# In a 16-layer selective-scan tower, TensorE's sum of states is placed directly behind the drive of the same slot

### Which function is being tuned?

```python
def mamba_layer(x, p):                       # x: tokens x 192; I = 384, N = 16, R = 48
    h = rmsnorm(x, nw)
    u, z = split(h @ in_w.T)                 # in-projection
    u = silu(causal_conv(u, cw, cb))         # four taps along the sequence
    dt_r, Bm, Cm = split(u @ xp_w.T)         # x-projection
    dt = softplus(dt_r @ dtw.T + dtb)        # dt-projection
    A = -exp(a_log)
    # for each t:  hs = exp(dt*A) * hs + (dt*u) * B ;  y = sum over n of hs * C
    y = selective_scan(u, dt, A, Bm, Cm, dp)
    y = y * silu(z)
    return x + y @ ow.T                      # out-projection
```

### What was edited?

In all slots but 2, 10 and 18 the call of `sum_states` moves from the end of the slot to the place directly behind the drive, ahead of the projections and transposes of the slot. Slots 2, 10 and 18 (the first sum of a third of a step) keep it at the end. The instructions, their number and their semaphores stay the same; only TensorE's program order differs.

```diff
                     if j + 1 < SLOTS:
                         drive(g, j + 1)
                     elif front:
                         drive(f, 0)
+                    if j >= 2 and j not in (2, 10, 18):
+                        sum_states(g, j - 2)
+                    elif j < 2 and not first:
+                        sum_states(b, SLOTS + j - 2)
                     if j == 3 and not first:
                         y_back(b, 2)
...
                     if front and j >= 21:
                         turn_dtu(f, j - 21, norm)
-                    if j >= 2:
+                    if j in (2, 10, 18):
                         sum_states(g, j - 2)
-                    elif not first:
-                        sum_states(b, SLOTS + j - 2)
```

### Where does the old version spend its time?

One profiled execution on the slowest core, in us unless ns is written; L12 is line 12 of the kernel. 1 busy time (PEld: TensorE's weight loads), 2 busy tenths in 40 slices (PEclk: granted clock), 3 DMA queues, 4 the chain that ended last, 5 costly groups with the idle time before them and its releaser, 6 DMA issues.

```text
span 12810.4 us, 204354 instructions
## 1 busy us (share of the span) xinstructions
PE 11177.2 (87%) x64152; PEld 6811.9 (53%) x64240; DVE 10340.8 (81%) x8535; ACT 9758.6 (76%) x20515; POOL 9562.7 (75%) x4813
## 2 busy tenths in 40 slices
PE   4999999999999999999999999999999999766657
PEld 2555555555555555555555555555555555422212
DVE  6888888888888888888888888888888888666666
ACT  5887888788878887888888887888788878555545
POOL 5888888888888888888888888888888888500000
PEclk7999999999999999999999999999999999878878
DMA  2111111111111111111111111111111111100000
GB/s 61 54 53 46 57 55 53 45 57 55 53 45 54 58 51 49 52 57 51 50 52 57 55 48 50 57 55 48 50 54 58 48 50 54 40 12 12 13 13 11
DMA packets 591676, 605.75 MB, mean 47 GB/s; under 512 B 47729, under 2 KB 580898, under 8 KB 590242
## 3 DMA queue, kind: packets, MB, share of 16 engines
q1 hardware_dynamic: 587554, 585.62, 14.2%
q0 software_dynamic: 3072, 6.30, 0.2%
HBM read 568.73 MB, written 10.49 MB: 45 GB/s over the span
## 4 chain that ended last, share of the span: by engine, by line
POOL 38%; issue 22%; PE 22%; DVE 13%; ACT 3%; POOLq 1%; DVEq 0%; DMA 0%; SPq 0%; ACTq 0%; another core or an unknown queue 0%
POOL state L538 30%; DVE state L965 5%; PE b_bank L1275 5%; PE y_bank L1288 4%; POOL exp_t L563 3%; POOL xn_rs L529 2%; POOL dt_w L552 2%; PE y_bank L1407 2%; DVE u_buf L928 1%; PE c_bank L1320 1%; POOL gated L545 1%; PE k_bank L1228 1%; PE f_bank L1220 1%; DVE u_buf L936 1%; ACT d_b L872 1%
## 5 line engine op out<-in xcount | busy, mean ns | idle before, releaser
L538 POOL TENSOR_TENSOR state<-state,c_bc 128x1024 f32<-128x1024 f32 x3072 | 7639.7, 2490 | 1410.3 <-DVE state L965 1393.9
L965 DVE TENSOR_TENSOR_SCAN state<-decay,b_bank 128x1024 f32<-128x1024 f32 x3072 | 6990.4, 2279 | 1709.4 <-PE b_bank L1275 1658.4
L706 ACT ACTIVATE decay<-dt_w,ea 128x508 f32<-128x508 f32 x6144 | 4025.3, 708 | 230.2 <-DVE state L965 194.7
L1275 PE MATMUL b_bank<-d_b,dtu_t 64*128 64x256 f32 x24576 | 3562.8, 409 | 385.7 <-DVE state L965 159.5
L1288 PEld LDWEIGHTS y_bank<-ident,state 128*128 128x128 f32 x24576 | 2840.4, 143 | 1254.7 <-issue 1123.5
L1288 PE MATMUL y_bank<-ident,state 128*128 128x128 f32 x24576 | 3317.3, 279 | 8.9 <-POOL state L538 7.9
L1275 PEld LDWEIGHTS b_bank<-d_b,dtu_t 64*128 64x128 f32 x24576 | 2165.2, 190 | 1089.0 <-issue 668.3
L719 ACT ACTIVATE d_b<-id,bt 128x64 f32<-128x64 f32 x8192 | 2054.8, 335 | 0.0
L1220 PE MATMUL f_bank<-xn_rs,win 96*128 96x512 f32 x1536 | 894.8, 711 | 142.8 <-POOL xn_rs L529 138.6
L1320 PE MATMUL c_bank<-gated,wbk 128*96 128x512 f32 x1536 | 722.5, 606 | 3.1 <-POOL gated L545 2.2
L647 ACT ACTIVATE exp_t<-u_buf 128x512 f32<-128x512 f32 x384 | 239.3, 623 | 637.2 <-DVE u_buf L928 637.2
(11 more groups left out here) (224 smaller groups left out, 11286.1 us busy)
## 6 DMA issues: line engine op xcount, KB each, us to landing
c_bc<-c_scratch SPq DMA_DIRECT2D x1024, 512.0 KB, 3.6
win<-in_w_in_dram SPq DMA_DIRECT2D x16, 576.8 KB, 4.3
c_scratch<-bct SPq DMA_DIRECT2D x512, 8.0 KB, 1.5
wbk<-in_w_back_dram SPq DMA_DIRECT2D x16, 288.0 KB, 4.2
xn_rs<-dt_w SPq DMA_DIRECT2D x32, 128.0 KB, 2.2
xn_rs<-state SPq DMA_DIRECT2D x32, 128.0 KB, 2.3
xn_rs<-win SPq DMA_DIRECT2D x32, 128.0 KB, 2.3
h_scratch<-c_bc SPq DMA_DIRECT2D x4, 768.0 KB, 3.4
```

The source lines that it names most:

```text
L538: pool.tensor_tensor(s_j, s_j, c_bc[:, QN * q:QN * q + QN, 2 * S * pr:2 * S * (pr + 1)].rearrange("p n (b t) -> p b n t", b=2), ALU.mult). ...
L706: act.activation(decay[:, grp % 3, :, n, 1:S], nd[:, :, 1:S], ACT.Exp, scale=ea[:, a:a + 1]).then_inc(decay_full, 1)
L965: dve.tensor_tensor_scan(state[:, j % RS, :, :, :].rearrange("p a n t -> p (a n t)"), decay[:, j // 2 % 3, 2 * pr:2 * pr + 2, :, :].rearra ...
L1275: ins = pe.matmul(out_v, dtu_t[rows, i, 2 * pr + h, :], d_b[rows, pr, h, QN * q:QN * q + QN, :], start=True, stop=True)
```

### How long did it take before?

| | before |
|---|---|
| median of 3 runs | 12817.39 us (12814.03 to 12825.59) |
| profiled execution, its own time | 12812.37 us |
| its span in the trace | 12810.4 us |
| busy: TensorE matmul, VectorE, ScalarE, GpSimd | 87%, 81%, 76%, 75% |
| from 5000 to 7000 us: the same four, busy us of 2000 | 1848, 1688, 1616, 1743 |
| granted TensorE clock in that stretch | 0.98 |

### Faster or slower?

Change in run time: +1.0%.

The changed kernel takes 12942.92 us (median of 4 runs, 12937.85 to 12947.68) against 12815.71 us before: a ratio of 1.0104, 95% interval 1.0085 to 1.0122. It is 127 us slower, about 1.0 us in each of the 128 steps.

A forecast was written before the change was run, and what follows sets the result against it. TensorE's work was taken as unchanged, with gain only where it waits at a projection while a ready sum stands behind. The square sum's loss cancels the gain of slots 21 to 23; 12817 - 65 gives about 12750 us, range 12680 to 12830.

The forecast's parts named there:

- projections come 1.04 us later within their slot: In slots with the moved sum, projections were put 1.04 us later, set against the gain; no net loss was counted.
- most results have slots of slack: Results that hang on the later projections were claimed to have whole slots to spare, so their lateness was priced at nothing.
- the square sum of slot 15: ScalarE already waits 0.95 us for it, then is busy up to its copy; taken to cancel what slots 21 to 23 give.
- is busy throughout that stretch and sets its end: Slots 21 to 23: sums fill shorter TensorE waits for GpSimd, but GpSimd is busy throughout and sets the end.
- The forecast gain: Boundary into the body's second step: the 1.04 us sum fits TensorE's 2.04 us wait; about 63 boundaries, 65 us.
- the loop's return: The body's other boundary: issue costs TensorE 2.94 us and the input is ready by then, so little is gained.
- The boundary that was read: Slot 0 of the body's second step: TensorE waits 2.04 us for GpSimd's scaled input; VectorE's scan idles 3.84 us.
- The strongest way to a slower kernel: ScalarE's lateness of about 1 us reaches the first drive, half a microsecond net per step: 12880 us; slower had chance 0.14.

### Why was the prediction wrong?

The main cause of the loss: in slots 12 and 13 TensorE's sum of states now delays the dt-projections, and so ScalarE's result for a VectorE operation of the softplus that reads two tensors from SBUF. That operation and GpSimd's product of the same slot exclude each other. Before, ScalarE's result came 0.50 us ahead of the end of VectorE's scan in slot 15, and VectorE started the operation 0.16 us before GpSimd started its product; the operation took 1.73 us. After, the result came 0.72 us behind the scan's end, GpSimd was first, and VectorE stood until the product was done: 3.30 us. From the scan of slot 14 to GpSimd's scaling of the next input a step became 1.27 us longer, 163 us in 128 steps, and the rest of the step gave back some 40 us of it. With those two slots alone put back in the old order, the kernel took 12734 us, 81 us less than before the change. With the new order kept in all slots and GpSimd's product made to wait for that operation, it took 12759 us, against 12943 us without the wait.

The prediction said that projections come 1.04 us later within their slot, that "most results have slots of slack", and that only the square sum of slot 15 has none. That is the step that failed. It priced lateness as lateness and put the late dt-projections at nothing. The result that hangs on them had half a microsecond of slack, not slots, and the price of being late was not the lateness but the exclusion. In the old order with the sum of slot 13 alone moved (12917 us), the result came 0.72 us behind the scan's end, and with that of slot 12 alone (12875 us) 0.24 us; the time from the scan of slot 14 to the scaling was 36.8 us in both, 1.27 us more than before. The Trainium skill says, on the page "SBUF — State Buffer", section "SBUF: two separate sides", that a VectorE instruction with two SBUF inputs and a GpSimd instruction that reads SBUF need the same ports, and that whichever starts first holds them for the whole instruction while the other is fully blocked. The traces here agree: 1.73 us beside a stretched product of 3.78 us, or 3.30 us beside an unstretched one of 2.38 us.

Which one is blocked isn't the same for the kernel. Before, GpSimd's blocked product cost nothing, as GpSimd had idle time behind it (1.08 us with the product stretched). After, VectorE was blocked, the next scan came 1.4 us late, and behind that scan GpSimd works without a pause up to the scaling of the next input. The forecast had read, rightly, that GpSimd "is busy throughout that stretch and sets its end", but it didn't ask what sets the stretch's beginning.

The forecast gain was 65 us: about 1.0 us at the boundary into the second step of the loop's body, where the sum fills TensorE's wait for the scaled input, and nothing at the loop's return. At that boundary the time from the scaling to the scan of slot 2 fell by 1.27 us in the mean, and at the loop's return by 0.63 us, some 122 us together. But the mechanism of the forecast is only part of this, and that the mean of 1.27 us lies near the forecast 1.0 us is luck. The boundary that was read was no typical one: it is the one second step of 55 in which TensorE's granted clock stayed at 2.4 GHz, where in the other 54 it fell to 1.2 GHz behind TensorE's wait for the scaling. With the clock up, the stretch took 6.64 us before and 5.76 us after, which is the forecast gain, 0.9 us. With the clock down it took 8.26 and 8.21 us: nothing. The mean fell because the clock went down in 27 of 55 second steps in place of 54. Why it did so less often isn't shown; it also fell less often, and the boundaries became shorter by 1.2 and 1.6 us a pair of steps, when slot 13 or slot 12 alone was moved and nothing at the boundaries.

Where the clock stayed up, the same exclusion took the gain back at a second place. VectorE's first silu of u, again with two SBUF inputs, then starts 0.43 us into GpSimd's gate, in place of 1.00 us, and waits for the gate and for the product behind it: 3.69 us in place of 0.82 us. This happened in all 28 second steps with the clock up and in none of the 27 others. In the 28, GpSimd's product of slot 2 starts 1.21 us after the end of the scan that it needs, in place of 0.08 us: VectorE has come early, and GpSimd is still at earlier work. From the scaling to the scan of slot 14, the second step as a whole gained nothing: 48.67 us before, 48.82 us after. That the collision has this price is shown, since a second wait on GpSimd, ahead of that gate, took the time from 12759 to 12551 us.

The strongest way to a slower kernel was named as ScalarE's lateness that reaches the next step's first drive, 12880 us. TensorE's wait for ScalarE there did grow, from 0.34 to 0.50 us in the rows read, but that is only about an eighth of the 1.27 us a step. The direction was right, and the path was another.

### What carries over to other kernels?

Before an engine's order is changed, list the VectorE instructions with two SBUF inputs that run near GpSimd's, and read from the timeline by how much each is first: here the margin was 0.16 us, and a result that came 0.74 us later reversed the order. Of two engines that exclude each other, let the one wait that has idle time behind it: here two added semaphore waits took the changed kernel from 12943 to 12551 us. And read a boundary in several turns of the loop, with the granted clock of each, before its time is multiplied by their number.

### What did the runs show of the hardware that was not expected?

The blocked time isn't shown as a wait: it lies in the duration of the blocked instruction (the softplus operation took 1.73, 3.30 and 3.78 us with the same shape), so a group's mean has to be compared between kernels, and a "busy" engine may be standing.

The wait can span two instructions of GpSimd: VectorE's silu of u that started 0.43 us into GpSimd's gate (1.26 us), with a product (2.33 us) right behind it, took 3.69 us and ended 0.56 us after that product. In the kernel before it started 0.99 us into the gate, took 0.82 us, and it was the product behind the gate that was stretched, to 2.82 us.

A dt-projection that stands directly before a drive overlaps with it. In the timeline of the changed kernel, the drive's first matmuls start 0.02 us after the projection's first:

```profile
6286.38 0.69 PE L1246 MATMUL c_bank<-dtr,wdt 49*128 49x512 f32 x1
6286.40 0.70 PE L1275 MATMUL b_bank<-d_b,dtu_t 64*128 64x256 f32 x2
```

In the kernels that have that order in slot 12, the time from the scan of slot 13 to that of slot 14 is 3.46 us, in the others 3.66 us. That the overlap is the reason is argued from the rows.
